# Output products of every other pair in three passes of high and low parts

## What was changed

For the odd pairs below 52 (26 of 64) the output product is made by `mm3` from fp32r parts. The transposed gated tokens of such a pair are evicted by ScalarE straight into the high part, and VectorE makes the low part from the same PSUM bank; ScalarE copies the pair's output weights into a high part, GpSimd subtracts it from the raw weights for the low part. Each part of the weights has one buffer. The buffers of raw output weights are four, no longer six. A raw buffer of such a pair is free when GpSimd has made its low part; of the other pairs, when the product is done.

```diff
-RAW, SPLIT, WO, CONV = 3, 3, 6, 4
+RAW, SPLIT, WO, CONV = 3, 3, 4, 4
+PARTED = [j for j in range(PAIRS - 3 * QP) if j % 2 == 1]
+def parted(j):
+    return sum(k < j for k in PARTED)
...
+    gT_hi = [sb(f"gT_hi{i}", [P, HID // 2], F32R) for i in range(2)]
+    gT_lo = sb("gT_lo", [P, HID // 2], F32R)
+    wo_hi, wo_lo = ([sb(n, [P, HID], F32R)] for n in ("wo_hi", "wo_lo"))
...
         def load_wo(j):
             if j >= LAST:
                 sp.wait_ge(w_lo_done, UNITS - 1)
+            elif j - WO in PARTED:
+                sp.wait_ge(wo_lo_done, parted(j - WO) + 1)
             elif j >= WO:
                 sp.wait_ge(pe_out, j - WO + 1)
...
             for j in part_pairs(c):
                 i = j % QP
-                last = nc.scalar.activation(gT[q % 2][:, i * P:(i + 1) * P], ps_misc[:, i * P:(i + 1) * P], ACT.Copy,
+                to = gT_part(gT_hi[q % 2], j) if j in PARTED else gT[q % 2][:, i * P:(i + 1) * P]
+                last = nc.scalar.activation(to, ps_misc[:, i * P:(i + 1) * P], ACT.Copy,
                                             scale=norm_w(j))
...
+        def split_wo_hi(j):
+            act.wait_ge(ld_wo[j % WO], 16 * (j // WO + 1))
+            if parted(j) >= len(wo_hi):
+                act.wait_ge(pe_out, PARTED[parted(j) - len(wo_hi)] + 1)
+            nc.scalar.activation(wo_part(wo_hi, j), wo_raw_at(j), ACT.Copy).then_inc(wo_hi_done, 1)
...
+        def gT_low(q):
+            dve.wait_ge(gT_done, q + 1)
+            pairs = [j for j in part_pairs(q) if j in PARTED]
+            if q >= 1:
+                dve.wait_ge(pe_out, QP * q)
+            for j in pairs:
+                i = j % QP
+                last = nc.vector.scalar_tensor_tensor(out=gT_part(gT_lo, j), in0=ps_misc[:, i * P:(i + 1) * P], scalar=norm_w(j),
+                                                      in1=gT_part(gT_hi[q % 2], j).bitcast(F32), op0=ALU.mult, op1=ALU.subtract)
+            last.then_inc(gT_lo_done, 1)
...
+        def split_wo_lo(j):
+            pool.wait_ge(wo_hi_done, parted(j) + 1)
+            nc.gpsimd.tensor_tensor(wo_part(wo_lo, j), wo_raw_at(j), wo_part(wo_hi, j).bitcast(F32),
+                                    ALU.subtract).then_inc(wo_lo_done, 1)
...
         def project_out(j):
             q, i, gi = j // QP, j % QP, j // PPG
-            pe.wait_ge(*((ld_wo[j % WO], 16 * (j // WO + 1)) if j < LAST else (ld_last[j - LAST], 16)))
+            if j in PARTED:
+                pe.wait_ge(wo_lo_done, parted(j) + 1)
+                pe.wait_ge(gT_lo_done, q + 1)
+            else:
+                pe.wait_ge(*((ld_wo[j % WO], 16 * (j // WO + 1)) if j < LAST else (ld_last[j - LAST], 16)))
...
-            nc.tensor.matmul(ps_out_of(j)[:, :], gT[q % 2][:, i * P:(i + 1) * P], wo_raw_at(j), start=j % PPG == 0,
-                             stop=j % PPG == PPG - 1 or j == PAIRS - 3).then_inc(pe_out, 1)
+            first, last = j % PPG == 0, j % PPG == PPG - 1 or j == PAIRS - 3
+            if j in PARTED:
+                done = mm3(nc, ps_out_of(j)[:, :], gT_part(gT_hi[q % 2], j), gT_part(gT_lo, j), wo_part(wo_hi, j),
+                           wo_part(wo_lo, j), first, last)
+            else:
+                done = nc.tensor.matmul(ps_out_of(j)[:, :], gT[q % 2][:, i * P:(i + 1) * P], wo_raw_at(j), start=first, stop=last)
+            done.then_inc(pe_out, 1)
```

More of the change, by code:

```diff
@@ L195, in build_all @@
     pe_tab, pe_tab2, tab_done, cum_t_done, ecum_done = sems("pe_tab pe_tab2 tab_done cum_t_done ecum_done")
-    w_hi_done, w_lo_done = sems("w_hi_done w_lo_done")
+    w_hi_done, w_lo_done, wo_hi_done, wo_lo_done, gT_lo_done = sems("w_hi_done w_lo_done wo_hi_done wo_lo_done gT_lo_done")
     pe_proj, pe_w, pe_tok, pe_cb, pe_pair, pe_gT, pe_out = sems("pe_proj pe_w pe_tok pe_cb pe_pair pe_gT pe_out")
@@ L247, in wo_raw_at, with gT_part, wo_part @@
         return wo_raw[j % WO][:, :] if j < LAST else w_raw3[:, (j - LAST) * HID:(j - LAST + 1) * HID]
+    def gT_part(t, j):
+        at = j % QP // 2
+        return t[:, at * P:(at + 1) * P]
+    def wo_part(t, j):
+        return t[parted(j) % len(t)][:, :]
     Y_LAG = TOK_LAG + 1
@@ L311, in ps_out_of, with quads_parted @@
         return ps_out if j < PAIRS - PPG else bank[0]
+    def quads_parted(n):
+        return min(n, len(PARTED) // sum(k < QP for k in PARTED))
     def f_unit(i):
@@ L558, in _ @@
                 gT_out(q)
+            for k in out_at(i + 1):
+                if k in PARTED:
+                    split_wo_hi(k)
             q = quad_at(i, SQ_LAG)
@@ L768, in _ @@
                 nc.vector.tensor_copy(cum_t[:, :], ps_gate[:, 0:H]).then_inc(cum_t_done, 1)
+            q = quad_at(i, EVICT_LAG + 1)
+            if q is not None and QP * q + QP - 1 in PARTED:
+                gT_low(q)
             q = quad_at(i, Y_LAG)
@@ L933, in _ @@
                 split_lo(i + 2)
+            for k in out_at(i + 1):
+                if k in PARTED:
+                    split_wo_lo(k)
             if i in (EXP_SLOTS[0] - 2, EXP_SLOTS[0] - 1):
@@ L977, in project_c @@
                 pe.wait_ge(gT_done, quads_before(t, GT_LAG))
+                pe.wait_ge(gT_lo_done, quads_parted(quads_before(t, GT_LAG)))
             if gi == 0:
@@ L1073, in transpose_gated @@
                 pe.wait_ge(gT_done, part)
+                pe.wait_ge(gT_lo_done, quads_parted(part))
             if part == quads_before(SUM_STEP + 2, GT_LAG):
@@ L1144, in _ @@
                 pe.wait_ge(gT_done, quads_before(i + 1, GT_LAG))
+                pe.wait_ge(gT_lo_done, quads_parted(quads_before(i + 1, GT_LAG)))
                 nc.tensor.matmul(ps_misc[:, 0:3], mask[:, 0:P], dist3[:, :], start=True, stop=True).then_inc(dist_pe, 1)
```

## The program it belongs to

```python
g = y * jax.nn.silu(gate)                       # y: the scan's result, 8192 channels
gg = g.reshape(b, s, G, INTER // G)             # G = 8 groups
gg = gg * jax.lax.rsqrt(jnp.mean(gg * gg, -1, keepdims=True) + EPS)
out = gg.reshape(b, s, INTER) * norm_w
return jnp.einsum('bsi,oi->bso', out, out_proj_w)   # 8192 channels -> 512
```

## Baseline

| | |
|---|---|
| time, median of 3 (lowest, highest) | 494.51 us (493.9, 494.54) |
| time of the profiled execution | 495.82 us |
| its span, slowest core (all cores) | 494.1 us (490.9 to 494.1) |
| TensorE busy, share of span | 472.8 us, 96% |
| VectorE, ScalarE, GpSimd busy | 344.8, 313.0, 277.8 us |
| share of TensorE in the chain that ended last | 76% |
| granted TensorE clock, mean of the slowest core | 0.996 |

### One profiled run, no edit

The page is one execution under the profiler, slowest core; times in us unless marked ns, Lnnn a source line. Parts: engine busy times, 40 slices in busy tenths (PEclk is TensorE's granted clock), DMA queues, the critical chain, the costliest instruction groups (busy, mean ns, idle before and its releaser), DMA issues.

```text
span 494.1 us, 6942 instructions; the slowest of 8 cores (490.9 to 494.1 us)
## 1 busy us (share of the span) xinstructions
PE 472.8 (96%) x2415; PEld 364.2 (74%) x2415; DVE 344.8 (70%) x547; ACT 313.0 (63%) x549; POOL 277.8 (56%) x178
## 2 busy tenths in 40 slices
PE   5997798999999999999999999999999999999995
PEld 1675587888888778888887888788878787764553
DVE  1896759776876577575774877577757685788952
ACT  2746777966976697769776876779675845221110
POOL 2339765897487567756686577656764646201000
PEclk9998999999999999999999999999999999999999
DMA  8584597489477847883888879965883351448500
GB/s 227 131 224 130 174 300 240 123 244 298 138 235 256 245 156 235 264 226 133 275 240 262 259 252 268 319 234 190 275 255 107 123 155 44 149 150 239 207 1 21
DMA packets 36898, 98.87 MB, mean 200 GB/s; under 512 B 3840, under 2 KB 10624, under 8 KB 35840
## 3 DMA queue, kind: packets, MB, share of 16 engines
q1 hardware_dynamic: 36576, 98.29, 65.1%
q10 hardware_dynamic: 288, 0.13, 0.1%
HBM read 98.08 MB, written 0.33 MB: 199 GB/s over the span
## 4 chain that ended last, share of the span: by engine, by line
PE 76%; issue 9%; DMA 4%; DVE 4%; POOL 3%; ACT 2%; SPq 0%; POOLq 0%; DVEq 0%
PE bank L84 15%; PE bank L86 15%; PE bank L85 14%; PE bank L1093 10%; PE bank L1061 8%; PE bank L1024 5%; PE bank L1065 5%; DMA attn<-in_xT 2%; DMA attn<-cum_rows 2%; PE bank L1080 1%; POOL attn L910 1%; DVE conv L601 1%; POOL w_lo L880 1%; DMA cum_rows<-x_tok 1%; DVE attn L626 1%
## 5 line engine op out<-in xcount | busy, mean ns | idle before, releaser
L880 POOL TENSOR_TENSOR w_lo<-w_raw,w_hi 128x1024 fp32r<-128x1024 f32 (+1 forms) x71 | 164.5, 2318 | 62.8 <-ACT w_hi L436 62.7
L601 DVE SCALAR_TENSOR_TENSOR conv<-bank,par,conv 128x511 f32<-128x511 f32 (+2 forms) x192 | 143.1, 745 | 6.9 <-ACT conv L441 2.4
L84 PE MATMUL bank<-x_hi,w_hi 128*128 128x512 f32 x284 | 119.2, 420 | 7.7 <-POOL w_lo L880 4.5
L85 PE MATMUL bank<-x_lo,w_hi 128*128 128x512 f32 x284 | 112.7, 397 | 0.0
L86 PE MATMUL bank<-x_hi,w_lo 128*128 128x512 f32 x284 | 112.6, 397 | 0.0
L641 DVE TENSOR_TENSOR x_tok<-bank,w_tab 128x512 f32<-128x512 f32 x64 | 44.0, 687 | 83.0 <-PE bank L1024 82.9
L441 ACT ACTIVATE conv<-bank,par 128x512 f32<-128x512 f32 x64 | 49.5, 774 | 80.1 <-PE bank L86 80.1
L436 ACT ACTIVATE w_hi<-w_raw 128x1024 fp32r<-128x1024 f32 (+1 forms) x71 | 71.3, 1005 | 4.5 <-DMA w_raw<-in_w_tiles 4.5
L1061 PEld LDWEIGHTS bank<-x_tok,attn 128*128 128x128 f32 x384 | 52.6, 191 | 28.3 <-issue 25.4
L885 POOL TENSOR_TENSOR f_raw<-f_raw 128x448 f32<-128x448 f32 x48 | 58.7, 1224 | 18.7 <-DMA f_raw<-in_w_ffn 18.7
L84 PEld LDWEIGHTS bank<-x_hi,w_hi 128*128 128x128 f32 x284 | 53.8, 190 | 18.7 <-POOL w_lo L880 6.7
(11 more groups left out here) (136 smaller groups left out, 643.2 us busy)
## 6 DMA issues: line engine op xcount, KB each, us to landing
w_raw<-in_w_tiles SPq DMA_DIRECT2D x64, 512.0 KB, 5.6
f_raw<-in_w_ffn SPq DMA_DIRECT2D x48, 448.0 KB, 5.8
wo_raw<-in_w_out SPq DMA_DIRECT2D x58, 256.0 KB, 5.9
attn<-cum_rows SPq DMA_DIRECT2D x8, 1024.0 KB, 8.5
w_early<-in_w_ffn SPq DMA_DIRECT2D x4, 896.0 KB, 10.5
attn<-in_w_ffn SPq DMA_DIRECT2D x4, 896.0 KB, 15.9
w_raw<-in_w_tiles SPq DMA_DIRECT2D x8, 256.0 KB, 6.1
wc<-in_w_tiles SPq DMA_DIRECT2D x8, 256.0 KB, 6.7
```

Source lines behind the costliest of these rows:

```text
L84: nc.tensor.matmul(dst, st_hi, mv_hi, start=first, stop=False)
L85: nc.tensor.matmul(dst, st_hi, mv_lo, start=False, stop=False)
L601: return nc.vector.scalar_tensor_tensor(out=acc, in0=src[:, lo - d:lo - d + n], scalar=scale, in1=acc, op0=ALU.mult, op1=ALU.add)
L880: nc.gpsimd.tensor_tensor(w_lo[t % SPLIT][:, at], w_raw[t % RAW][:, at], w_hi[t % SPLIT][:, at].bitcast(F32), ALU.subtract).then_inc(w_lo_ ...
```

## Measured

Faster: a run takes 0.55% less time than it did.

The changed kernel takes 491.92 us (median of 5, 490.92 to 492.43) against 494.54 us (median of 5): 2.6 us less, a ratio of 0.9945 with a 95% interval of 0.9928 to 0.9962. The time lies inside the predicted range; the gain is 0.65 of the 4.0 us forecast, and its interval is 1.9 to 3.6 us. Times and ratios here are of runs in the faster of the chip's two states, and a ratio need not be exactly the quotient of the two medians beside it.

The account below looks back on a forecast made before the run. The prediction took TensorE to bound the kernel where the change acts: 494.5 us, less 4.4 us for 26 shorter products, plus 0.4 us for late low parts and PSUM waits, gives 490.5 us, range 489.4 to 494.2.

Parts of the forecast that it names:

- the predicted range: Whole kernel: 489.4 to 494.2 us, likeliest 490.5 us; chance of faster 0.80, within 0.2% 0.10, slower 0.10.
- the 4.0 us forecast: Whole kernel: 4.4 us saved on 26 changed pairs, less 0.4 us for late low parts and PSUM waits.
- TensorE bounds the kernel there, and what leaves its stream leaves the end: Between 190 and 255 us TensorE is busy all 65.00 us; time taken off it shortens the kernel if operands arrive.
- 0.17 us for each changed pair, because three passes stand for about four: Output product on TensorE: 0.86 us in fp32 against 0.69 us for three fp32r passes; 26 pairs save 4.4 us.
- The splitting costs ScalarE 13 us and GpSimd 30 us, off the path: Output-weight parts beside TensorE: 26 x 0.5 us of high parts on ScalarE, 26 x 1.16 us of low parts on GpSimd.
- The low weights arrive in time: GpSimd's low output weights: ready before the product wants them, since GpSimd works more than a step ahead.
- A held load keeps the queue back "by a microsecond or so", and 0.4 us is lost in all: Load queue: even pairs' loads wait for a product, delaying those behind; 0.4 us taken off for late low parts and PSUM waits.
- The way to the other side: Steps with gated quad or score exponential: late GpSimd or held queue costs 0.5 us per changed pair, 13 us, giving 503 us.

## Afterwards

### Why the prediction was right, and which of its terms was too small

**The main cause.** The kernel became 2.6 us faster (ratio 0.9945) because 26 fp32 products of 0.86 us each became three passes of 0.69 to 0.70 us together, on an engine that is busy in every microsecond of the main loop. With nothing but these passes put in, over operands that lay ready and with all six buffers of output weights kept, the main loop from pair 8 to pair 63 (start of TensorE's transposes to start) fell from 336.8 to 332.6 us on every core. The whole time of that kernel is too scattered to show it: ratio 0.9941, 0.9905 to 0.9977, which is 1.1 to 4.7 us less. Of the 4.2 us the changed kernel lost 0 to 2.0 us, 1.2 us on the mean core. That loss needs the four buffers: with six of them and all of the splitting it was 0.2 us. The forecast gain of 4.0 us is outside what was measured, 1.9 to 3.6 us; the range held the time because it reached down to a gain of 0.3 us.

**TensorE bounds the kernel there, and what leaves its stream leaves the end.** Right. Before, it was busy in 65.00 of 65 us between 190 and 255 us at full granted clock, and the passes alone took 4.2 us off the main loop for 26 x 0.16 = 4.2 us of work.

**0.17 us for each changed pair, because three passes stand for about four.** Right within a hundredth: 0.86 against 0.70 us in the timeline after. The Trainium skill says on the page "FP8 and Floating Point Precision", in "TensorE Precision Notes", that true fp32 goes through the array in four passes, high and low parts each with each. The trace comes near it: the fp32 product has two records 0.43 us apart, each nearly two fp32r passes of 0.23 us, and 0.86 / 0.23 is 3.7.

**The splitting costs ScalarE 13 us and GpSimd 30 us, off the path.** Right for ScalarE (busy 326.7 us, was 313.0) and nearly so for GpSimd, whose low parts of the output weights cost 33.4 us. GpSimd's busy time rose by 41.7 us in all (319.5 us, was 277.8); 8.3 us of that are its subtractions on feed-forward weights, which took longer than before. With six buffers and all of the splitting, the mean loss above the fastest core of that run was 0.2 us, and the waits of TensorE for the gate's silu were at most 0.31 us. With three of the 26 copies taken from ahead of the score exponentials, the loss stayed at 1.2 us. So the splitting by itself took almost nothing. With four buffers it has a part in the loss that is not shown: with all the splitting and fp32 products the main loop lost 1.7 us in the mean, and four buffers alone cost it 1.4 us, though they held the loads longer.

**The low weights arrive in time.** Right. In the changed kernel TensorE has no wait for them, and none for the low tokens. The prediction took off 0.4 us for late low parts and for PSUM banks. No late part is in the profiled execution; the waits are for the gate's bank and, on two cores, for the convolution.

**A held load keeps the queue back "by a microsecond or so", and 0.4 us is lost in all.** This is the term that was too small, in the hold as in what it costs. The prediction saw that an even pair's load waits for the product of its own step, and took it for harmless since loads are issued several steps ahead. But that product stands at the end of a step of 5 to 6 us. The load of output weights left 2.8 us after the load ahead of it in the mean, where it had been 0.4 us; the 44% of them that were held left 5.6 us after it, and 7.9 us at most. SyncE issues in program order, so the feed-forward and the projection weights behind it left as late. GpSimd's waits for feed-forward weights went from 8.7 to 21.3 us, ScalarE waited for GpSimd, and at two of the score exponentials (near 280 and 333 us) ScalarE, which then has 5 us of scores and table loads without a pause, gave back the gate's bank late. TensorE waited up to 1.24 us, and the mean core lost 1.2 us in place of 0.4.

On some cores the lateness took a second way, by VectorE. Its operation on the scores took 2.28 us in all 48 occurrences from 110 us on, before and with the passes alone. Where GpSimd, whose work the waits had moved, began a subtraction just ahead of it, it took up to 4.48 us. In the changed kernel two cores of eight had it at 4.43 and 4.46 us, and on both TensorE then waited 0.32 and 0.35 us for the convolution besides the silu; they lost 1.3 us each. With four buffers alone it was this that told the cores apart: the four that lost 2.3 to 3.6 us had it at 4.36 to 4.43 us, and the four that lost 0.3 us or less had it at 3.60 us or less.

The runs with the buffers changed bear this out. Four in place of six in the kernel before, with nothing else, cost 2.4 us (ratio 1.0048, interval 1.0029 to 1.0067). Four with the passes and no splitting gave back most of the passes' gain (ratio 0.9976, interval 0.9949 to 1.0002; 2.9 us lost on the mean core). The change with six buffers lost 0.2 us. The change loses less than the passes with four buffers do, 1.2 against 2.9 us. A likely reason is that a changed pair's buffer is free once GpSimd has made its low part, before the product, and with it the loads are 2.8 us apart and not 4.2 us. It was not tried by itself, and with fp32 products the early release brought nothing (1.7 against 1.4 us). The page "Perfetto Trace Analysis" of the Trainium skill, in "Optimization Strategy", has consistent bubbles on the engine that should be saturated as a possible sign of too few buffers. Here the sign is weaker: TensorE's own row shows one or two waits in most cores, near the score exponentials, and it is SyncE's issues, of which 44% were held, and GpSimd's waits that show the lack.

**The way to the other side.** The prediction put 503 us on a late GpSimd or a held queue, as half a microsecond in each changed pair. The held queue was there, but it reached TensorE only in the one or two places of a core where ScalarE or VectorE had no slack.

**What stays open.** The time is that of the slowest of eight cores, and the cores reach pair 8 between 98.8 and 102.1 us after, 99.5 and 102.6 us before; that scatter enters the time and was not studied. In the two profiled executions the mean core ended 4.3 us earlier, 3.0 us of it won in the main loop and 1.3 us ahead of pair 8, while the slowest core ended 3.4 us earlier. The losses of the main loop are read from one execution of each kernel. The time with six buffers has a faster projection in it, so how much of its ratio of 0.9868 is the buffers' is known only from the main loop: about 1 us on the mean core.

### What to carry to other kernels

When a change takes a buffer to pay for other tiles, look at the queue that fills it. A load that waits for its buffer holds every load behind it on the same issuing engine, and the cost shows on whoever waits for those, here GpSimd and ScalarE, before it shows on the engine that sets the pace. Look at where in its step the reader of the buffer stands: here it stood at the end, and a hold lasted 5.6 us and not one. Read it from the distance between issues, and judge it where the least slack is, not by the average step. Replacing fp32 products by three fp32r passes paid 0.16 us for a 128x128 by 128x512 product here, where the splitting had idle engines to go to and only the room was short.

### What the runs showed of the hardware

TensorE's pace on the same instructions differed slightly between kernels. In the one that kept 38 sign tiles and six buffers the twelve passes of a projection took 2.85 us, and 2.89 us in the timelines of the kernels before and after and of the passes with four buffers on the same chip. Its tensors lie at other places in SBUF; whether that did it was not tried.

VectorE and GpSimd held each other up. VectorE's operation on the scores, over two SBUF operands of 128x2048, took 2.28 to 2.30 us in all 160 occurrences, over the eight kernels from 110 us on, in which GpSimd had nothing under way when it began. Behind a weight subtraction of GpSimd it took its 2.28 us and nearly all that was left of the subtraction: 4.40 us where a subtraction of 2.41 us had begun 0.16 us before it. The other way round, a subtraction that began up to 0.45 us behind it took 4.1 to 4.6 us and not 2.4. The Trainium skill's page "SBUF — State Buffer", in "SBUF: two separate sides", has a VectorE operation with two SBUF inputs and a GpSimd operation that reads SBUF shut each other out of a shared pair of ports, for the whole instruction of the one that starts first. The traces agree, with these numbers.
